# Routing a mixture of experts in eight parts of 512 tokens in place of four of 1024

### Which function is being tuned?

```python
gate_logits = xt @ Wg + bg
top_v, top_i = jax.lax.top_k(gate_logits, TOPK)
expert_label = jax.nn.one_hot(top_i, E, dtype=xt.dtype).sum(axis=1)
seq = jnp.cumsum(expert_label, axis=0) * expert_label
valid = (seq > 0) & (seq <= capacity)
slot = (seq - 1.0).astype(jnp.int32)
flat_idx = jnp.where(valid, jnp.arange(E, dtype=jnp.int32)[None, :] * capacity + slot, E * capacity)
src = jnp.broadcast_to(xt[:, None, :], (T, E, d)).reshape(-1, d)
buf = jnp.zeros((E * capacity + 1, d), xt.dtype).at[flat_idx.reshape(-1)].set(src)
disp = buf[:-1].reshape(E, capacity, d)
h = jax.nn.silu(jnp.einsum('ecd,edh->ech', disp, W1)) * jnp.einsum('ecd,edh->ech', disp, W2)
out = jnp.einsum('ech,ehd->ecd', h, W3)
...
sel = jnp.take_along_axis(all_expert_output, top_i[:, :, None], axis=1)
routing_w = jax.nn.softmax(top_v, axis=-1)
y = (routing_w[:, :, None] * sel).sum(axis=1)
```

### What does the change do?

Both mixtures route in eight parts of four tiles. Each part has its own normalisation, logits, counts and list; the first three powers of GpSimd before its sends become four, and each of the first four of its six groups of sends is followed by one more. VectorE normalises the next part before it turns to the list of this one. The routing block holds 48 sends as before, and the experts' block the last 16.

```diff
--- before.py
+++ after.py
@@ -1348,8 +1348,8 @@
         def route(tag, ctx, xn, idx, wts, send):
 
 
-            QUARTERS, PER = 4, TILES // 4
-            ln = norm_parts(ctx, f"{tag}n", keep=xn, pieces=QUARTERS)
+            PARTS, PER = GROUPS, TILES // GROUPS
+            ln = norm_parts(ctx, f"{tag}n", keep=xn, pieces=PARTS)
             wg = sbuf(ctx, f"{tag}wg", [P, P])
             wgh = sbuf(ctx, f"{tag}wgh", [P, P], FR)
             wgl = sbuf(ctx, f"{tag}wgl", [P, P], FR)
@@ -1393,15 +1393,14 @@
                     nc.gpsimd.affine_select(out=upto[:], in_=ones[:], compare_op=ALU.is_ge, fill=0.0, base=0,
                                             pattern=[[1, P]], channel_multiplier=-1).then_inc(made, 1)
                     pool.wait_ge(made, 6)
-                    ln.power(pool, 0)
-                    ln.power(pool, 1)
-                    ln.power(pool, 2)
+                    for q in range(4):
+                        ln.power(pool, q)
                     pool.wait_ge(zeroed, 16 * (SLOTS // P + 1))
-                    for q in range(QUARTERS - 1):
+                    for q in range(PARTS - 2):
                         pool.wait_ge(idx_ok, q + 1)
                         send(pool, q * PER, (q + 1) * PER)
-                        if q == 0:
-                            ln.power(pool, 3)
+                        if q + 4 < PARTS:
+                            ln.power(pool, q + 4)
 
                 @block.tensor
                 def _(pe):
@@ -1424,15 +1423,12 @@
                         t.then_inc(t_ok, 1)
 
 
-                    for q in range(QUARTERS):
-                        for g in (2 * q, 2 * q + 1):
-                            ln.turn(pe, g, g % 2)
+                    for q in range(PARTS):
+                        ln.turn(pe, q, q % 2)
                         if q == 0:
                             pe.wait_ge(w_ok, 2)
-                        for g in (2 * q, 2 * q + 1):
-                            logits(g, g % 2)
-                        for g in (2 * q, 2 * q + 1):
-                            turn(g, g % 2)
+                        logits(q, q % 2)
+                        turn(q, q % 2)
 
                         pe.wait_ge(lab_ok, q + 1)
                         if q == 0:
@@ -1444,14 +1440,12 @@
 
                 @block.scalar
                 def _(act):
-                    for q in range(QUARTERS):
-                        for g in (2 * q, 2 * q + 1):
-                            ln.high(act, g, g % 2)
-                        for g in (2 * q, 2 * q + 1):
-                            act.wait_ge(l_ok, g + 1)
-                            if g >= 2:
-                                act.wait_ge(t_ok, g - 1)
-                            nc.scalar.activation(lgT[:, g % 2, :], lt[g % 2][:], ACT.Copy).then_inc(lc_ok, 1)
+                    for g in range(PARTS):
+                        ln.high(act, g, g % 2)
+                        act.wait_ge(l_ok, g + 1)
+                        if g >= 2:
+                            act.wait_ge(t_ok, g - 1)
+                        nc.scalar.activation(lgT[:, g % 2, :], lt[g % 2][:], ACT.Copy).then_inc(lc_ok, 1)
                     act.wait_ge(d_ok, 1)
                     nc.scalar.activation(ex[:], s1[:], ACT.Exp).then_inc(e_ok, 1)
 
@@ -1519,26 +1513,27 @@
                         i.then_inc(idx_ok, 1)
 
                     ln.start(dve, 1)
-                    for q in range(QUARTERS):
-                        ln.newton(dve, q)
-                        for g in (2 * q, 2 * q + 1):
-                            ln.normalise(dve, g, g % 2)
-                        for g in (2 * q, 2 * q + 1):
-                            ln.low(dve, g, g % 2)
-                        if q + 2 < QUARTERS:
-                            ln.start(dve, q + 2)
+                    ln.start(dve, 2)
+                    ln.newton(dve, 0)
+                    ln.normalise(dve, 0, 0)
+                    for q in range(PARTS):
+                        ln.low(dve, q, q % 2)
+                        if q + 1 < PARTS:
+                            ln.newton(dve, q + 1)
+                            ln.normalise(dve, q + 1, (q + 1) % 2)
+                        if q + 3 < PARTS:
+                            ln.start(dve, q + 3)
                         if q == 0:
                             dve.wait_ge(made, 6)
-                        for g in (2 * q, 2 * q + 1):
-                            dve.wait_ge(t_ok, g + 1)
-                            nc.vector.tensor_tensor(LG[:, g * 4:g * 4 + 4, :],
-                                                    tl[g % 2][:].rearrange("p (j e) -> p j e", j=4)[:, :, 0:E],
-                                                    bg[:].unsqueeze(1).broadcast_to([P, 4, E]), ALU.add).then_inc(lg_ok, 1)
-                        dve.wait_ge(lg_ok, 2 * q + 2)
+                        dve.wait_ge(t_ok, q + 1)
+                        nc.vector.tensor_tensor(LG[:, q * 4:q * 4 + 4, :],
+                                                tl[q % 2][:].rearrange("p (j e) -> p j e", j=4)[:, :, 0:E],
+                                                bg[:].unsqueeze(1).broadcast_to([P, 4, E]), ALU.add).then_inc(lg_ok, 1)
+                        dve.wait_ge(lg_ok, q + 1)
                         places(q)
 
                     nc.vector.tensor_tensor(s1[:], m2[:], m1[:], ALU.subtract).then_inc(d_ok, 1)
-                    dve.wait_ge(idx_ok, QUARTERS)
+                    dve.wait_ge(idx_ok, PARTS)
                     dve.wait_ge(e_ok, 1)
                     link(nc.vector.tensor_scalar(s1[:], ex[:], 1.0, None, ALU.add))
                     link(nc.vector.reciprocal(r1[:], s1[:]))
```

### What does the profiler show before the change?

The page is one execution under the profiler, slowest core; times in us unless marked ns, Lnnn a source line. Parts: engine busy times, 40 slices in busy tenths (PEclk is TensorE's granted clock), DMA queues, the critical chain, the costliest instruction groups (busy, mean ns, idle before and its releaser), DMA issues. The chain is left out here.

```text
span 2305.7 us, 46367 instructions
## 1 busy us (share of the span) xinstructions
PE 1852.9 (80%) x12962; PEld 1701.5 (74%) x12962; DVE 1363.1 (59%) x5549; ACT 1261.6 (55%) x3411; POOL 603.6 (26%) x856
## 2 busy tenths in 40 slices
PE   7689999999999999977329504999999999633930
PEld 6579999999999999966229503888888888523930
DVE  6645555555555555565614556888888888752422
ACT  2256676676666766732114203888888888312410
POOL 1232222322222323211740374001011010173036
PEclk9779999999999999988559755999999999856975
DMA  3400000000000000000124110000000000012312
GB/s 94 115 2 0 0 0 0 0 0 0 0 0 0 0 0 0 0 11 1 37 60 124 45 48 13 1 2 0 0 0 0 0 0 1 3 36 83 107 51 74
DMA packets 64443, 52.38 MB, mean 23 GB/s; under 512 B 7849, under 2 KB 56747, under 8 KB 64113
## 3 DMA queue, kind: packets, MB, share of 16 engines
q1 hardware_dynamic: 56176, 38.26, 5.8%
q0 software_dynamic: 8192, 13.23, 2.0%
HBM read 34.51 MB, written 20.52 MB: 24 GB/s over the span
## 5 line engine op out<-in xcount | busy, mean ns | idle before, releaser
L702 ACT ACTIVATE a0prob<-a0prob,a0nm 128x512 f32<-128x512 f32 (+3 forms) x512 | 286.3, 565 | 251.9 <-DVE a0nm L758 251.9
L758 DVE CUSTOM_DVE_ANT_0 a0prob<-a0ps,a0bc 128x512 f32<-128x512 f32 (+3 forms) x512 | 230.8, 485 | 267.7 <-issue 267.7
L646 PE MATMUL a0pg<-a0V,a0PT 128*128 128x128 f32 x2560 | 327.0, 275 | 0.8 <-DVE x L773 0.5
L646 PEld LDWEIGHTS a0pg<-a0V,a0PT 128*128 128x128 f32 x2560 | 316.5, 191 | 12.3 <-issue 1.2
L1187 ACT ACTIVATE a1prob<-a1prob,a1nm 128x512 f32<-128x512 f32 (+3 forms) x512 | 280.1, 553 | 1.1 <-DVE a1nm L1263 1.1
L1263 DVE CUSTOM_DVE_ANT_0 a1prob<-a1ps,a1bias 128x512 f32<-128x512 f32 (+3 forms) x512 | 222.3, 486 | 3.5 <-issue 3.4
L535 POOL TENSOR_TENSOR a0Mc<-a0Mh,one 128x128 fp32r<-128x128 f32 x128 | 51.2, 400 | 561.7 <-PE a0pg L590 557.1
L709 ACT ACTIVATE a0PT<-a0pt 128x512 f32<-128x512 f32 (+1 forms) x384 | 187.9, 524 | 13.5 <-PE a0pt L630 3.8
L1272 DVE TENSOR_TENSOR a1PTl<-a1pt,a1PTh 128x512 fp32r<-128x512 f32 (+1 forms) x256 | 147.9, 620 | 79.0 <-ACT a1PTh L1194 79.0
L630 PE MATMUL a0pt<-ident,a0prob 128*128 128x128 f32 x1280 | 181.9, 273 | 0.0
L1059 PE MATMUL a1pt<-ident,a1prob 128*128 128x128 f32 x1280 | 180.8, 274 | 0.3 <-ACT a1prob L1187 0.3
(11 more groups left out here) (374 smaller groups left out, 4539.3 us busy)
## 6 DMA issues: line engine op xcount, KB each, us to landing
m1w<-in_W SPq DMA_DIRECT2D x24, 256.0 KB, 3.8
m2w<-in_W SPq DMA_DIRECT2D x24, 256.0 KB, 3.7
slots_in<-zeros SPq DMA_DIRECT2D x40, 64.0 KB, 1.6
m1in<-slots_in SPq DMA_DIRECT2D x8, 320.0 KB, 3.8
slots_out<-m1res SPq DMA_DIRECT2D x8, 320.0 KB, 3.4
m2in<-slots_in SPq DMA_DIRECT2D x8, 320.0 KB, 3.7
slots_out<-m2res SPq DMA_DIRECT2D x8, 320.0 KB, 3.2
skew<-a0rows SPq DMA_DIRECT2D x1, 2056.0 KB, 9.4
```

The lines of the kernel that those rows point to most:

```text
L646: y = nc.tensor.matmul(o, PT[:, b], V[vp][:, j, p, :], start=(j == 0), stop=(j == i))
L702: nc.scalar.activation(s, s, ACT.Exp, bias=negmax[p][:, i:i + 1], scale=-1.0, accum_out=total[p][:, i:i + 1]).then_inc(exp_ok, 1)
L758: nc.vector.tensor_tensor_reduce(out=prob[p][:, START[i]:START[i] + w], in0=bank[:, at:at + w], in1=bc[p][:, S - w:S], scale=-1.0, scalar= ...
```

### How fast was the old version?

| | before |
|---|---|
| time, median of 3 runs | 2306.14 us (2301.3 to 2309.55) |
| span of the profiled execution | 2305.7 us |
| TensorE matmul busy | 1852.9 us, 80% |
| VectorE busy | 1363.1 us, 59% |
| ScalarE busy | 1261.6 us, 55% |
| GpSimd busy | 603.6 us, 26% |
| sends of the first mixture, first and last start | 1099.8, 1188.2 us |
| sends of the second mixture, first and last start | 2014.3, 2102.9 us |

### Faster or slower?

Run time went up by 1.4%.

| | before | after |
|---|---|---|
| time, median | 2305.32 us (2301.3 to 2309.55) | 2337.39 us (2336.51 to 2340.59) |
| ratio | | 1.0143 [1.0126, 1.0159] |
| span of the profiled execution | 2305.7 us | 2338.9 us |
| first mixture: start of the first statistic to start of the last send | 1075.2 to 1188.2: 113.0 us | 1072.8 to 1202.1: 129.3 us |
| second mixture: the same | 1989.7 to 2102.9: 113.2 us | 2005.0 to 2134.8: 129.8 us |

The change makes the kernel 1.4% slower. Of the 33.2 us between the two spans, 16.3 us and 16.6 us lie in the two stretches of the table. The small rest lies outside them and partly cancels: the first mixture begins 2.4 us earlier, and the stretches behind the last sends take 1.4 us and 1.3 us longer.

The account below looks back on a forecast made before the run. GpSimd's sends bounded routing before; VectorE, at about 12 us a part, was to become the limit. Each of two stages loses 17 to 18 us, plus 35 us in all: 2341 us, range 2327 to 2350.

Parts of the forecast that it names:

- The chain's length: VectorE's list making, both mixtures: about 27 small dependent operations, 8.3 us before, 0.19 us each at 32 columns, 7.6 us a part.
- VectorE becomes the limit: Routing block: a part takes VectorE about 12 us, more than its eight GpSimd sends at 10.2 us.
- The sends behind the block: Routing block's end: it comes 18 us later than 2077.1 us, with 16 sends still behind it.
- The first list: VectorE's first list in the second mixture: ready about 3 us earlier, at 2010.2 us instead of 2013.3.
- the gap of 5.9 us at the block's end: GpSimd's gap between the routing block's 48 sends and the last 16: 5.9 us before, no change to it forecast.
- 17 to 18: Loss in us for each of the two mixture stages, summed as 2 x 17 to 18, plus 35 us.
- The strongest rival: Routing: under 10.2 us a part on VectorE, GpSimd stays the limit, about 2307 us; called unlikely, no separate chance given.
- A power between sends: GpSimd's sends, in the rival's case: three more powers inside them, 1.7 us each at most, paid by the earlier first list.

### Why was the prediction right?

Predicted were 2341 us (2327 to 2350) and a slowdown; measured were 2337.39 us, ratio 1.0143. The main cause is that the list of slots is made by a chain of some 27 small dependent VectorE operations, with one wait of 1.2 us for TensorE's counts in it, whose length hardly depends on the number of tokens: 8.3 us for 1024 tokens, 7.7 us for 512. Eight chains a stage for four are 28.4 us more (8 x 7.7 less 4 x 8.3). VectorE's last operation of the routing block came about 30 us later in its stage (107.6 us after the first statistic for 77.8); it had been 9.7 us ahead of the end of GpSimd's 48 sends there, and now the last 16 sends wait for it. With eight lists alone, and everything else in four parts as before, the kernel took 2329.33 us beside 2302.06: 27.3 us, most of the loss of 33 us.

- **The chain's length.** The prediction took 0.19 us for an operation of 32 columns for each partition and 7.6 us for the chain. Measured were 0.19 us and 7.7 us: halving the tile takes 0.03 us off an operation of 0.22 us. The Trainium skill, page "VectorE: DVE Perf Modes", section "The TRN2 errata — SBUF-src ops pay a fixed extra latency per instruction", says that a VectorE instruction that reads SBUF pays a fixed cost whatever its size, so that many small tiles pay it once each. In the same section the Trainium skill gives (N+151)/0.96 ns for a float32 tensor_tensor addition of N columns, checked there at 512 and 2048; as an estimate by it this is 0.224 us for 64 columns and 0.191 us for 32. The traces agree, with 0.22 us and 0.19 us for the chain's tensor_tensor operations.
- **VectorE becomes the limit.** The prediction set 12 us a part on VectorE against 10.2 us for eight sends. Measured were 12.1 us, of which VectorE waited about 1.8 us for logits and 1.2 us for counts. GpSimd waited 5.2 us in the second mixture for lists after the first, where it had waited 0.3. With four more operations a list the time rose by about 13.6 us (14.4 expected) and the stages by 7.2 and 6.7 us, so little or none of VectorE's chain is hidden. The new order, in which VectorE normalises the next part before it makes a list, was not tried by itself; but it still waited for logits in all eight parts after that work, so the trace gives no sign that the order held a list back.
- **The sends behind the block.** The 16 sends that stand in the experts' block cannot start before VectorE has ended the routing block. GpSimd stood idle for 16.8 us around it where it had been 5.9, and these 10.9 us are two thirds of the 16.6 us that the stage lost; the list of the first eight of the 16 was there from 2099.4 us, 13.3 us before VectorE was through. With one more part sent inside the block the loss fell from 1.43% to 0.80%, though VectorE was as slow: about 14.5 us of the loss hang on where the sends are cut.
- **Two terms were mis-sized, and they nearly cancel.** The first list was to come 3 us earlier; it came 1.7 us earlier (21.97 us after the first statistic for 23.64). VectorE waits 1.7 us for the gate's bias to arrive from DRAM where it had waited 0.7, since it is through its first statistics sooner and the bias comes 3.2 us after the first of them either way, and 1.8 us for ScalarE's copy of the first turned tiles where it had waited 0.8, since it has no second group to normalise meanwhile. The other way, the prediction carried the gap of 5.9 us at the block's end over unchanged. That gap follows GpSimd's own last send; where VectorE ends the block, 2.2 us lie between its last operation (2112.68) and the next send. The work of the block ends 20.2 us later, counted from the stage's first statistic (107.6 us for 87.4), and this less 3.8 us of gap gives 16.4 us a stage, for the 17 to 18 predicted. The prediction's own terms end the block 18.6 us later (2095.7 for 2077.1), which would have made 2343 us; it went on with 17 to 18 and gave no reason. That the sum came within 4 us is thus in part luck: the first list was put 1.3 us a stage too early, the gap 3.8 us too long, and the rounding took off another 1 us.
- **The strongest rival** was that GpSimd stays the limit, its three further powers between sends paid by the earlier first list, about 2307 us. It needed a part to take VectorE under 10.2 us, and the chain alone took 7.7. A power between sends took 1.05 to 1.11 us on four columns, where the prediction set up to 1.7, so it was cheaper than assumed, and that did not help.
- **What the finer normalisation and logits did.** Both halves of the change cost, each by itself: eight lists with all else in four parts 27.3 us, and normalisation and logits in eight parts with the lists left at four 15.4 us (2317.44 us; the trace shows 11.6 us of it in the two stages). Together they cost less than the sum, 33 us. The second loss is of another kind: a list for 1024 tokens needs the logits of two parts of 512, and these go through one after the other, 5.7 us apart where it was 1.4. So the first list comes 4.8 us later, and the sends, which are the path again, all start later; the powers between them add about 1.4 us.

What stays open is how the two losses share the 33 us in the changed kernel, where the first list came early and not late. Of the 1.4 us and 1.3 us by which the stretches behind each mixture's last send grew, the first is less than this stretch varies by from kernel to kernel here (5.1 us); the second is the largest of five differences of 0.3 to 1.3 us from the kernel before, and no run was made for it.

### What carries over to other kernels?

A finer pipeline pays only while each stage's time for a piece shrinks with the piece. Before cutting in halves, measure the stage that is a chain of small dependent operations: if it takes 8.3 us for a whole and 7.7 us for a half, compare what its engine needs for two halves, all its other work included, with what the next engine needs for them (here two periods of 12.1 us, 24.2 us, against 20.4 us of sends), and count all that stands behind the block's end, which an engine that was ahead before may now set.

### What did the runs show of the hardware?

- What the end of a block costs depends on who ends it. From GpSimd's last indirect send to its first in the next block lay 5.9 us before, 5.9 and 6.0 us with four lists and 7.0 and 6.6 us with seven parts sent (first and second mixture). With VectorE last, in the changed kernel, it was 2.4 and 2.2 us from VectorE's last operation. So some 4 us behind GpSimd's last send are hidden when another engine ends the block later. What GpSimd does in them no profile here shows.
- GpSimd's power depends on its few columns: 1.64 us for 128x8, 1.01 us for 128x4, while VectorE's operations between 4 and 64 columns took 0.15 to 0.23 us nearly all; in the list's chain those that subtract or add a column of values took 0.24 us and more, up to 0.54 us.
- TensorE does its sparse work here at the lower of its two clocks for the most part. Before, the stretch had a mean granted clock of 0.57, with two groups of 512 tokens worked one behind the other; with one group at a time it was 0.50, that is 1.2 GHz throughout. The kernel with only the lists in eight parts had 0.56, the one with only the pieces in eight 0.51. VectorE's wait for the logits did not shrink with the part: 9.0 us in a stage, 8.6 us before, in eight waits each time.
